# H-DFT in three chunks of 128 channels instead of four of 96, with its shuffles cut finer

## The chip, the cores and the metric

The kernel runs on one core of a Trainium2 chip. The metric is the device time of one execution in microseconds; the kernel before took 2114.35 us (median of 3 runs, 2111.57 to 2119.02).

## What is computed

A MetaFormer block on x of shape (4, 64, 64, 384), channels last. First a spectral token mixer with a residual, then a feed-forward block with a residual:

```python
def _L0_conv_ref(x, w1, b1, w2, b2):                 # nb = 8 blocks of bs = 48 channels
    xf = jnp.fft.rfft2(x, axes=(1, 2), norm='ortho')  # (B, 64, 33, 384), complex
    o1 = gelu(block-diagonal complex 48x48 product with w1, plus b1)   # real and imaginary part
    o2 = softshrink(block-diagonal complex product with w2, plus b2, 0.01)
    return jnp.fft.irfft2(o2, s=(H, W), axes=(1, 2), norm='ortho')

x = x + _L0_conv_ref(_ln_c(x), ...)
t = t + gelu(_ln_t(t) @ in_weight.T + in_bias) @ out_weight.T        # 384 -> 1536 -> 384
```

## The kernel before

**Tiling.** Tokens go in 32 batches of 512, eight to an image. The transforms are matmuls with DFT matrices: the W-DFT per batch, then, per group of four frequencies along W (eight groups to an image, 32 in all), the H-DFT, layer 1, layer 2 and the inverse H transform; the inverse W transform is again per batch and adds the residual. The Nyquist column of an image has steps of its own with the image's first group. Most matmuls are three half-precision products each (high by high, high by low, low by high; `product`, L1129).

**H-DFT and shuffle.** `hdft` (L1138) takes one chunk of channels of a group: per chunk four frequencies by three products, 12 matmuls, with the channels as the stationary side and the 128 columns of the DFT matrix (real and imaginary part) moving. `CCH` is 4 chunks of `PAIR` = 96 channels, two weight blocks of 48 each; `KT` is 3. ScalarE writes the high half into `gf` (`hdft_out`, L985), VectorE the low half (`hdft_low`, L814). Layer 1 wants, for each block of 48 channels, the real parts on partitions 0 to 47 and the imaginary parts on 48 to 95 of `l1in`. `shuffle` (L521) moves them there with DMAs on the queue of SyncE (SP below): two shuffles per group, each after two chunks, each of four DMAs of 96 KB (real or imaginary, first or second block of the chunks). `l1` (L1155) takes two blocks per part, four parts, and waits for the shuffle of its half.

**Staging.** A prologue (`PRO`) runs the W-DFT and the groups of image 0. Then 32 batches of feed-forward work follow, each of 12 steps `m`; a step has a half tile of 9 matmuls into the hidden layer (`mm_up`, L1272) and a half tile of 12 matmuls back (`mm_down`, L1288). Behind each half tile is a slot, 768 in all, and the frequency work of images 1 to 3 is put into the slots of the first 24 batches.

**The planner.** `slots` (L211) fills them. Per batch some items stand at given places (`fixed`, L143): the loads, the inverse W transform in two parts, the statistics, the transposes `XT` of the activations. Of the other TensorE items one is taken per slot: the first that is ready, W-DFT before all, then by image, then the oldest group, then the latest stage (`STAGES`). `after` (L169) lists what an item waits for and by how many slots; in `[(SH, n, q // 2, 2)]` layer 1 stands two slots or more behind its shuffle. `PACE_W` and `PACE_G` (L162) open the W-DFT of each batch and the groups of each image at a first slot and then every so many slots. In one slot, items without TensorE go in the order fixed, columns load, x load, shuffle, Nyquist shuffle, stores, and the transposes come behind the TensorE item. A TensorE item has one of three PSUM banks, or two of them where it is paired.

**Queues.** Every engine runs its items in the planner's order. SP issues all DMAs of the slots, and its waits stand in that order too. The columns load of group g + 2 (two DMAs, 768 KB) comes when group g has run its last H-DFT part, in the same slot as that group's last shuffle and ahead of it.

Of the kernel before, what the change touches and what calls it, by code (L numbers as in the profile page):

```python
# [13 lines left out]
P = 128  # L14
# [121 lines left out]
    return out  # L136


def uses(kind):
    return 2 if kind in PAIRED else 1  # L140

# [17 lines left out]
    return out  # L159


PACE_W = {1: (0, 3), 2: (168, 6), 3: (310, 9)}  # L162
PACE_G = {1: (24, 14), 2: (200, 18), 3: (376, 20)}
STAGES = (IH, NL2, L2, NL1, L1, NHD, HD)
EARLY = (CL, XL, SH, NSH, YS, VS, LO, NLO)
# [3 lines left out]
def after(kind, n, q):  # L169

    img = n * PER_IMG
    if kind == XL:
        return [(WD, n - XBUF, 1, 1)]
    if kind == ST:
        return [(XL, n, 0, 3)]
    if kind == NM:
        return [(ST, n, 0, 2)]
    if kind == WD:
        return [(NM, n, 0, 1), (YS, n - 2, 0, 1), (YS, n - 1, 0, 0)] if q == 0 else [(WD, n, 0, 1)]
    if kind == YS:  # L180
        return [(WD, n, 1, 2)]
    if kind == CL:
        return [(CL, n - 1, 0, 1), (HD, n - 2, 3, 1)] + [(NHD, (n - 2) // PER_IMG, 0, 1)] * nyq(n - 2) + [(YS, n + PER_IMG - 1, 0, 2)] * nyq(n)
    if kind == HD:
        return [(HD, n, q - 1, 1), (CL, n, 0, 3), (SH, n - 1, q // 2, 2), (HD, n - 1, 3, 1)]
    if kind == SH:
        return [(HD, n, 2 * q + 1, 1), (L1, n - 1, 2 * q + 1, 1)]
    if kind == L1:
        return [(L1, n, q - 1, 1), (SH, n, q // 2, 2), (LO, n, q - 2, 0), (LO, n - 1, 2 + q, 0), (L1, n - 1, 3, 1)]
    if kind == LO:  # L190
        return [(L1, n, q, 1), (L2, n - 1, q // 2 * 2 + 1, 1)]
    if kind == L2:
        return [(L2, n, q - 1, 1), (LO, n, q // 2 * 2 + 1, 2), (IH, n - 1, q % 2, 1), (L2, n - 1, 3, 1)] + [
                    (NL2, (n - 1) // PER_IMG, q, 1)] * (nyq(n - 1) and q < 2)
    if kind == IH:
        return [(IH, n, 0, 1)] * q + [(L2, n, 2 + q, 2), (VS, n - 1, q, 2), (IH, n - 1, 1, 1)] + [
            (NL2, n // PER_IMG, 1, 2)] * nyq(n)
    if kind == VS:
        return [(IH, n, q, 1)]
    if kind == NHD:  # L200
        return [(HD, img, 3, 1)]
    if kind == NSH:
        return [(NHD, n, 0, 1)]
    if kind == NL1:
        return [(NSH, n, 0, 2)]
    if kind == NLO:
        return [(NL1, n, 0, 1)]
    return [(NLO, n, 0, 2), (L2, img, 2 + q, 1)] + [(NL2, n, 0, 1)] * q


def slots():  # L211
    keys = sorted((n, m, half) for n in range(NBATCH) for m in range(MT) for half in range(2))
    at = {key: [] for key in keys}
    for n in range(NBATCH):
        for place, items in fixed(n).items():
            at[(n,) + place] += [i for i in items if i[0] != XT]
    todo, opens = {}, {}
    for b in range(1, B):
        for i in range(PER_IMG):
            n = b * PER_IMG + i  # L220
            for kind, parts in ((XL, 1), (ST, 1), (NM, 1), (WD, 2), (YS, 1), (CL, 1), (HD, 4), (SH, 2), (L1, 4), (LO, 4),
                                (L2, 4), (IH, 2), (VS, 2)):
                for q in range(parts):
                    todo[kind, n, q] = b
            opens[WD, n, 0] = PACE_W[b][0] + i * PACE_W[b][1]
            opens[HD, n, 0] = PACE_G[b][0] + i * PACE_G[b][1]
        for kind, parts in ((NHD, 1), (NSH, 1), (NL1, 1), (NLO, 1), (NL2, 2)):
            for q in range(parts):
                todo[kind, b, q] = b
    for item in prologue():  # L230
        todo.pop(item, None)
    put = {}
    paired = False
    for p, key in enumerate(keys):
        def ready(item):
            return p >= opens.get(item, 0) and all(
                pred[0:3] not in todo and p >= put.get(pred[0:3], -99) + pred[3] for pred in after(*item))

        def take(kinds):
            for item in sorted(i for i in todo if i[0] in kinds and ready(i)):  # L240
                at[key] += [item]
                put[item] = p
                del todo[item]

        for kind in EARLY:
            take([kind])
        was, paired = paired, any(i[0] in PAIRED for i in at[key])
        pick = [i for i in todo if i[0] in ON_PE and not paired and ready(i) and not (i[0] in PAIRED and was)]
        if pick:
            best = min(pick, key=lambda i: (i[0] != WD, todo[i], i[1] if i[0] in (IH, L2, L1, HD) else i[1] * PER_IMG,  # L250
                                            STAGES.index(i[0]) if i[0] in STAGES else 0, i[2]))
            at[key] += [best]
# [41 lines left out]
def metaformer(nc, x, w1, b1, w2, b2, w_in, b_in, w_out, dft, dft16, signs, ones, out):  # L294
# [24 lines left out]
    with ExitStack() as ctx:  # L319
# [50 lines left out]

        cols_sb = sb("cols", [P, 2, UG, 2 * C], F16)
        gf = sb("gf", [P, CCH, 2, 2, FQ], F16)
        l1in = sb("l1in", [P, NB, 2, FQ], F16)
        o1 = sb("o1", [P, 2, 2 * FQ])
        l2in = sb("l2in", [P, 2, NB, FQ], F16)
# [55 lines left out]
        s1_stats, s1_mv, s1_vpe, s1_rstd, s1_norm = (sem(n) for n in (  # L431
            "s1_stats", "s1_mv", "s1_vpe", "s1_rstd", "s1_norm"))
        wdft_done, y_hi, y_evac = sem("wdft_done"), sem("y_hi"), sem("y_evac")
        cols_in, l1_in = sems("cols_in"), sems("l1_in")
        v_stored, v_head = sems("v_stored"), sems("v_head")
        hdft_done, g_hi, g_evac = sem("hdft_done"), sem("g_hi"), sem("g_evac")
        o1_hi, o1_lo, nyq_g_hi, nyq_o1_hi, nyq_o1_lo = (sem(n) for n in (
# [34 lines left out]
        def _(sp):  # L472
# [35 lines left out]
            def load_cols(g):  # L508

                if nyq(g):  # L510
                    for p in range(2):
                        sp.wait_ge(y_stored[p], y_stores(g + PER_IMG - 2 + p))
                held = g - 2
                if held >= 0:
                    sp.wait_ge(hdft_done, (held + 1) * CCH)
                    if nyq(held):
                        sp.wait_ge(nyq_hdft_done, held // PER_IMG + 1)
                for th in range(2):
                    sp.dma_start(cols_of(g)[th::2], spectrum_cols(g, th)).then_inc(cols_in[g % 2], DMA)  # L519

            def shuffle(g, half):  # L521
# [4 lines left out]
                for r in range(2):  # L526
                    for j in range(2):
                        blocks = slice(4 * half + j, 4 * half + j + 3, 2)
                        sp.dma_start(l1in[r * BS:(r + 1) * BS, blocks],  # L529
                                     gf[j * BS:(j + 1) * BS, 2 * half:2 * half + 2, r]).then_inc(l1_in[half], DMA)  # L530

            def nyq_shuffle(i):
                sp.wait_ge(nyq_g_evac, i + 1)
# [70 lines left out]
            def work(i):  # L604
# [107 lines left out]
        def _(dve):  # L712
# [99 lines left out]
                dve.tensor_scalar(down[:, 1:2], down[:, 1:2], pow2[:, 2:3], None, ALU.mult).then_inc(scales_ready, 1)  # L812

            def hdft_low(g, q, bk):  # L814
                dve.wait_ge(g_hi, g * CCH + q + 1)
                hi, lo = (gf[0:PAIR, q, :, i] for i in range(2))
                dve.scalar_tensor_tensor(lo, bk[0:PAIR, :].rearrange("p (r f) -> p r f", r=2), G_SCALE, hi, ALU.mult, ALU.subtract).then_inc(g_evac, 1)  # L817

            def o1_low(g, q):
                dve.wait_ge(o1_hi, g * 4 + q + 1)  # L820
# [140 lines left out]
        def _(act):  # L961
# [21 lines left out]
                act.dma_start(bin_sb[:, :], b_in.rearrange("(m p) -> p m", p=P)).then_inc(bias_in, DMA)  # L983

            def hdft_out(g, q, bk):  # L985
                if g >= 1:
                    act.wait_ge(l1_in[q // 2], g * 4 * DMA)
                act.wait_ge(hdft_done, g * CCH + q + 1)
                act.activation(gf[0:PAIR, q, :, 0], bk[0:PAIR, :].rearrange("p (r f) -> p r f", r=2), ACT.Copy,  # L989
                               scale=G_SCALE).then_inc(g_hi, 1)  # L990

            def l1_gelu(g, q, bk):
# [122 lines left out]
        def _(pe):  # L1115
# [22 lines left out]
            def hdft(g, q, bk):  # L1138
                if q == 0:
                    pe.wait_ge(cols_in[g % 2], cols_loads(g))  # L1140
                cols2 = cols_of(g).rearrange("p u (s c) -> p u s c", s=2)
                out_u = bk[0:PAIR, :].rearrange("p (r u k) -> p u r k", r=2, u=UG)
                for u in range(UG):
                    dft_h = h_fwd_dc if u == 0 and nyq(g) else h_fwd
                    mm = product(out_u[:, u], cols2[:, u, :, q * PAIR:(q + 1) * PAIR],
                                 dft_h.rearrange("p s (r k) -> p s r k", r=2))
                mm.then_inc(hdft_done, 1)

# [6 lines left out]
            def l1(g, q, bk):  # L1155
                if g == 0 and q == 0:
                    pe.wait_ge(small_w_ready, 2)
                    pe.wait_ge(ones_in, N_ONES * DMA)
                pe.wait_ge(l1_in[q // 2], (g + 1) * 4 * DMA)
                for b in (2 * q, 2 * q + 1):  # L1160
                    mm = product(bk[0:PAIR, b % 2 * FQ:(b % 2 + 1) * FQ], w1_b[:, :, b], l1in[0:PAIR + 1, b])
                mm.then_inc(l1_done, 1)
# [58 lines left out]
            def emptied(kind, n, part):  # L1221
# [1 line left out]
                if kind == WD:  # L1223
                    pe.wait_ge(y_evac, n * TPB + part + 1)
                if kind == HD:
                    pe.wait_ge(g_evac, n * CCH + part + 1)
                if kind == L1:
                    pe.wait_ge(l1_act, n * 4 + part + 1)
                if kind == L2:
# [156 lines left out]
```

## Time and profile before

| | us |
|---|---|
| median of 3 runs | 2114.35 (2111.57 to 2119.02) |
| profiled execution | 2120.57 |
| its span, first to last instruction | 2118.8 |
| TensorE busy (PE) | 2005.5 |
| VectorE busy (DVE) | 1190.2 |
| ScalarE busy (ACT) | 856.1 |
| GpSimd busy (POOL) | 168.2 |

Times in the profile are in microseconds from the first instruction. PE stands for matmuls, PEld for the loads of their stationary side, which overlap them, SPq for the instructions with which SyncE issues DMAs. The ends of matmuls are modelled, so the time that a run of matmuls costs is read from start to start.

### The profile page before, as it was taken

What the parts mean: (1) busy time and instruction counts of PE and PEld (TensorE: products, weight loads), DVE (VectorE), ACT (ScalarE), POOL (GpSimd) and SP (SyncE); (2) the same over time, 40 slices, a digit from 0 to 9 for tenths busy, and PEclk for the clock granted to TensorE, in tenths of its full rate; (3) what the DMA queues carried; (4) which work ended last, traced back from release to release, by engine and by line L of the source; (5) the groups of instructions that cost most, each with busy time, mean ns of one, the idle gap of its engine ahead of it and who ended that gap; (6) DMA issues with size and microseconds to landing.
All of it is one profiled execution on the core that took longest, in us unless ns stands there. A gap on an engine that the chain in (4) does not pass through costs nothing.

```text
span 2118.8 us, 34479 instructions
## 1 busy us (share of the span) xinstructions
PE 2005.5 (95%) x13732; PEld 1117.8 (53%) x13732; DVE 1190.2 (56%) x2370; ACT 856.1 (40%) x1417; POOL 168.2 (8%) x293
## 2 busy tenths in 40 slices
PE   4695899999999999999999999999999999999999
PEld 1573345555565446556555456555555545555554
DVE  6576675555555675455566555555445444545543
ACT  6385554444343444344455334444344222222221
POOL 2144220000000120000011000000000000000000
PEclk8698999999999999999999999999999999999999
DMA  7854463333333563244343344332333222222320
GB/s 250 235 173 146 153 209 102 110 98 98 99 105 103 160 188 92 90 127 113 105 142 120 105 120 124 90 98 88 98 92 90 60 60 61 60 60 60 77 59 30
DMA packets 236380, 235.66 MB, mean 111 GB/s; under 512 B 118184, under 2 KB 227898, under 8 KB 236220
## 3 DMA queue, kind: packets, MB, share of 16 engines
q1 hardware_dynamic: 234596, 233.43, 38.3%
q8 instruction: 109, 1.79, 0.3%
q14 instruction: 51, 0.42, 0.1%
q10 hardware_dynamic: 1624, 0.03, 0.0%
HBM read 106.79 MB, written 75.50 MB: 86 GB/s over the span
## 4 chain that ended last, share of the span: by engine, by line
PE 83%; DMA 4%; SPq 4%; DVE 4%; ACT 2%; issue 2%; POOL 1%; DVEq 0%; ACTq 0%; POOLq 0%
PE bank L1284 33%; PE bank L1296 32%; PE bank L1132 9%; PE bank L1196 4%; PE bank L1122 4%; DMA l1in<-gf 2%; SPq L529 2%; ACT stage_x L967 1%; DMA region_in<-x3s 1%; DVE stats L725 1%; SPq L597 1%; SPq L519 1%; DVE y L774 1%; DMA spectrum_w<-y 0%; POOL rstd L652 0%
## 5 line engine op out<-in xcount | busy, mean ns | idle before, releaser
L1296 PE MATMUL bank<-wout_hi,region_out 128*128 128x384 f16 x3072 | 814.6, 327 | 1.8 <-DVE x L903 1.8
L1284 PE MATMUL bank<-region_in,win_hi 128*128 128x512 f16 x2304 | 689.4, 381 | 19.9 <-DMA region_in<-x3s 17.9
L1106 ACT ACTIVATE region_out<-bank,bin_sb,down 128x512 f32<-128x512 f32 x384 | 298.1, 776 | 771.3 <-PE bank L1284 768.7
L1296 PE MATMUL bank<-wout_lo,region_out 128*128 128x384 f16 x1536 | 501.6, 327 | 0.0
L1296 PEld LDWEIGHTS bank<-wout_hi,region_out 128*128 128x128 f16 x3072 | 300.6, 98 | 270.4 <-issue 74.3
L1284 PE MATMUL bank<-region_in,win_lo 128*128 128x512 f16 x1152 | 438.2, 380 | 0.0
L894 DVE TENSOR_SCALAR region_out<-region_out,up 128x512 f16<-128x512 f32 x384 | 184.0, 479 | 301.8 <-ACT region_out L1106 301.7
L1284 PEld LDWEIGHTS bank<-region_in,win_hi 128*128 128x128 f16 x2304 | 217.3, 98 | 244.6 <-issue 30.0
L896 DVE SCALAR_TENSOR_TENSOR region_out<-region_out,up 128x512 f16<-128x512 f32 x384 | 288.5, 751 | 13.7
L1296 PEld LDWEIGHTS bank<-wout_lo,region_out 128*128 128x128 f16 x1536 | 150.7, 98 | 90.4 <-issue 0.9
L1284 PEld LDWEIGHTS bank<-region_in,win_lo 128*128 128x128 f16 x1152 | 112.9, 98 | 137.4 <-issue 2.3
L822 DVE SCALAR_TENSOR_TENSOR l2in<-o,sinv,l2in 96x512 f16<-96x512 f32 x128 | 100.0, 782 | 140.6 <-ACT l2in L1002 137.7
L817 DVE SCALAR_TENSOR_TENSOR gf<-bank,gf 96x512 f16<-96x512 f32 x128 | 87.5, 684 | 114.6 <-ACT gf L989 114.4
L861 DVE TENSOR_TENSOR x<-bank,x 128x384 f32<-128x384 f32 x128 | 65.4, 552 | 140.9 <-PE bank L1122 140.9
L1132 PE MATMUL bank<-mats,cols 128*96 128x128 f16 x1584 | 115.2, 226 | 15.2 <-DMA cols<-spectrum_w 15.2
L1132 PEld LDWEIGHTS bank<-mats,cols 128*96 128x96 f16 x1584 | 109.4, 129 | 37.7 <-issue 21.8
L996 ACT ACTIVATE o<-bank,l_down 96x512 f32<-96x512 f32 x128 | 86.3, 679 | 99.7 <-PE bank L1132 92.0
L662 POOL TENSOR_TENSOR vpe<-mv,row 128x4 f32<-128x4 f32 x32 | 6.8, 212 | 1453.3 <-DVE mv L871 1453.3
L840 DVE SCALAR_TENSOR_TENSOR z<-bank,lam,relu 128x384 f32<-128x384 f32 x128 | 78.0, 613 | 75.4 <-ACT relu L1011 75.2
L1132 PE MATMUL bank<-l1in,w 97*96 97x256 f16 x768 | 103.6, 274 | 16.8 <-DMA l1in<-gf 16.5
L989 ACT ACTIVATE gf<-bank 96x512 f16<-96x512 f32 x128 | 75.2, 589 | 106.1 <-PE bank L1132 100.8
L1011 ACT ACTIVATE relu<-bank,lam 128x384 f32<-128x384 f32 x128 | 72.8, 577 | 95.9 <-PE bank L1132 95.4
(92 smaller groups left out, 1542.6 us busy)
## 6 DMA issues: line engine op xcount, KB each, us to landing
x<-x_dram SPq DMA_DIRECT2D x34, 768.0 KB, 4.7
spectrum_w<-y SPq DMA_DIRECT2D x32, 768.0 KB, 5.4
cols<-spectrum_w SPq DMA_DIRECT2D x64, 384.0 KB, 4.4
l1in<-gf SPq DMA_DIRECT2D x256, 96.0 KB, 2.6
out_dram<-x SPq DMA_DIRECT2D x32, 768.0 KB, 3.6
inverse_h<-y SPq DMA_DIRECT2D x62, 384.0 KB
region_in<-inverse_h SPq DMA_DIRECT2D x62, 384.0 KB
stage_x<-x_dram SPq DMA_DIRECT2D x29, 768.0 KB, 5.6
```

The lines of the kernel that those rows point to most:

```text
L817: dve.scalar_tensor_tensor(lo, bk[0:PAIR, :].rearrange("p (r f) -> p r f", r=2), G_SCALE, hi, ALU.mult, ALU.subtract).then_inc(g_evac, 1)
L822: dve.scalar_tensor_tensor(lo, o1[0:PAIR, q % 2].rearrange("p (n f) -> p n f", n=2), sinv[0:PAIR, 0:1], hi, ALU.mult, ALU.subtract).then_i ...
L840: dve.scalar_tensor_tensor(z[:, m, hb * 4 * PAIR:(hb + 1) * 4 * PAIR], bk[:, 0:4 * PAIR], lam[:, 0:1], relu[:, q % 2], ALU.add, ALU.min).t ...
L894: dve.tensor_scalar(h16[i][:, 0], h32[i], up[:, 2:3], None, ALU.mult).then_inc(h_hi, 1)
L896: dve.scalar_tensor_tensor(h16[i][:, 1], h32[i], up[:, 2:3], h16[i][:, 0], ALU.mult, ALU.subtract).then_inc(h_lo, 1)
L996: act.activation(o1[0:PAIR, q % 2], bk[0:PAIR, :], ACT.Gelu, scale=l1_down[0:PAIR, :]).then_inc(l1_act, 1)
L1106: act.activation(h32[m % HBUF], bank[0][:, 0:NT], ACT.Gelu, bias=bin_sb[:, m:m + 1], scale=down[:, 0:1]).then_inc(gelu_done, 1)
L1122: pe.matmul(banks[h2][to, 0:C], mat[rows, rows], src(th, h2)[rows], start=True, stop=True, tile_position=(h2 * HT, th * HT)).then_inc(done, 1)
L1132: mm = pe.matmul(dst, a[:, sa], b[:, sb], start=i == 0, stop=i == 2)
L1196: mm = pe.matmul(banks[du][:, 0:C].rearrange("p (n c) -> p n c", n=NB), mat[rows, r], z4[rows, r], start=r == 0, stop=last, tile_position= ...
L1284: mm = pe.matmul(bank[0][:, 0:NT].rearrange("p (t n) -> p t n", t=TPB), w[:, k, hid], xa[:, s, :, k], start=(i == 0), stop=(i == last))
L1296: mm = pe.matmul(bank[2 + t][:, 0:C], h16[m % HBUF][:, s, t * P:(t + 1) * P], w[:, m], start=(m == 0 and part == 0), stop=(m == MT - 1 and ...
```

## The change

In the slots the H-DFT takes three chunks of 128 channels; the prologue keeps its four of 96. A chunk of 128 doesn't end at a block's edge, so the new shuffles cut the blocks: `SHUFFLES` lists per chunk the block, the first row in the chunk, the first row in the block and the size, each done for the real and the imaginary part, 6, 8 and 6 DMAs. Each shuffle stands in the slot after its chunk, layer 1 three slots or more behind the shuffle that it needs (`SHUFFLE_FOR_L1`). The shuffles of the slots count on three semaphores of their own. The W-DFT of images 2 and 3 gets other paces.

```diff
+def hdfts(g):
+
+    return CCH if g < PER_IMG else KT
+
+
+def hdft_count(g, q):
+
+    return g * CCH + q + 1 if g < PER_IMG else PER_IMG * CCH + (g - PER_IMG) * KT + q + 1
+
+
+SHUFFLES = (((0, 0, 0, BS), (1, BS, 0, BS), (2, 2 * BS, 0, 32)),
+            ((2, 0, 32, 16), (3, 16, 0, BS), (4, 64, 0, BS), (5, 112, 0, 16)),
+            ((5, 0, 16, 32), (6, 32, 0, BS), (7, 80, 0, BS)))
+SHUFFLE_FOR_L1 = (0, 1, 2, 2)
...
-PACE_W = {1: (0, 3), 2: (168, 6), 3: (310, 9)}
+PACE_W = {1: (0, 3), 2: (140, 8), 3: (300, 9)}
...
     if kind == HD:
-        return [(HD, n, q - 1, 1), (CL, n, 0, 3), (SH, n - 1, q // 2, 2), (HD, n - 1, 3, 1)]
+        return [(HD, n, q - 1, 1), (CL, n, 0, 3), (SH, n - 1, q, 2), (HD, n - 1, KT - 1, 1)]
     if kind == SH:
-        return [(HD, n, 2 * q + 1, 1), (L1, n - 1, 2 * q + 1, 1)]
+        return [(HD, n, q, 1), (L1, n - 1, q + 1, 1)]
     if kind == L1:
-        return [(L1, n, q - 1, 1), (SH, n, q // 2, 2), (LO, n, q - 2, 0), (LO, n - 1, 2 + q, 0), (L1, n - 1, 3, 1)]
+        return [(L1, n, q - 1, 1), (SH, n, SHUFFLE_FOR_L1[q], 3), (LO, n, q - 2, 0), (LO, n - 1, 2 + q, 0), (L1, n - 1, 3, 1)]
...
+            def slot_shuffle(g, c):
+
+                sp.wait_ge(g_evac, hdft_count(g, c))
+                sp.wait_ge(l1_done, (g - 1) * CCH + c + 2)
+                for r in range(2):
+                    for b, at, to, size in SHUFFLES[c]:
+                        sp.dma_start(l1in[r * BS + to:r * BS + to + size, b],
+                                     gf[at:at + size, c, r]).then_inc(l1_slot_in[c], DMA)
...
             def hdft_out(g, q, bk):
-                if g >= 1:
+                if 1 <= g <= PER_IMG:
                     act.wait_ge(l1_in[q // 2], g * 4 * DMA)
-                act.wait_ge(hdft_done, g * CCH + q + 1)
-                act.activation(gf[0:PAIR, q, :, 0], bk[0:PAIR, :].rearrange("p (r f) -> p r f", r=2), ACT.Copy,
+                if g > PER_IMG:
+                    act.wait_ge(l1_slot_in[q], (g - PER_IMG) * 2 * len(SHUFFLES[q]) * DMA)
+                act.wait_ge(hdft_done, hdft_count(g, q))
+                width = gf_width[hdfts(g)]
+                act.activation(gf[0:width, q, :, 0], bk[0:width, :].rearrange("p (r f) -> p r f", r=2), ACT.Copy,
                                scale=G_SCALE).then_inc(g_hi, 1)
...
-                    mm = product(out_u[:, u], cols2[:, u, :, q * PAIR:(q + 1) * PAIR],
+                    mm = product(out_u[:, u], cols2[:, u, :, q * width:(q + 1) * width],
...
-                pe.wait_ge(l1_in[q // 2], (g + 1) * 4 * DMA)
+                if g < PER_IMG:
+                    pe.wait_ge(l1_in[q // 2], (g + 1) * 4 * DMA)
+                else:
+                    c = SHUFFLE_FOR_L1[q]
+                    pe.wait_ge(l1_slot_in[c], (g - PER_IMG + 1) * 2 * len(SHUFFLES[c]) * DMA)
```

What is left out follows from these: `hdft_low` writes `width` partitions, and counts of H-DFT parts go through `hdft_count`.

## Rows read from the trace of the kernel before

**Rows 1.** The page: busy time and share, granted clock in 40 slices, final chain.

```profile
PE 2005.5 (95%) x13732; PEld 1117.8 (53%) x13732; DVE 1190.2 (56%) x2370; ACT 856.1 (40%) x1417; POOL 168.2 (8%) x293
PEclk8698999999999999999999999999999999999999
...
PE 83%; DMA 4%; SPq 4%; DVE 4%; ACT 2%; issue 2%; POOL 1%; DVEq 0%; ACTq 0%; POOLq 0%
```

**Rows 2.** Busy time by stretch: from:to and length, each engine, PEclk, DMA share, GB/s.

```profile
213.00:1640.00 1427.00, 1401.19 (x9792) 780.44 (x9793) 816.30 (x1630) 626.46 (x1036) 85.05 (x157) 1.00 0.40 116
1640.00:2119.00 479.00, 471.66 (x2594) 241.94 (x2592) 231.54 (x452) 104.80 (x152) 12.64 (x27) 1.00 0.23 58
```

**Rows 3.** Waits of PE from 205 us: who for whom, total us, times, longest.

```profile
PE bank L1284 <- DMA region_in<-x3s: 17.9, 4, 12.9
PE bank L1132 <- DMA l1in<-gf: 13.0, 10, 2.5
...
PE bank L1132 <- DMA nyq_l1in<-nyq_g: 2.7, 1, 2.7
```

**Rows 4.** Groups by form: first from 213 to 1640 us, then two from 450 us.

```profile
L1132 PE MATMUL bank<-mats,cols 128*96 128x128 f16 x1188 | 82.9, 220 | 0.0
...
L1132 PEld LDWEIGHTS bank<-mats,cols 128*96 128x96 f16 x1020 | 68.3, 123 | 12.6 <-issue 0.3
...
L1132 PEld LDWEIGHTS bank<-w,l2in 97*128 97x128 f16 x1008 | 52.2, 98 | 14.6 <-DVE gf L817 0.3
```

**Rows 5.** Timeline of PE: start, us, instruction; an H-DFT part and a layer 2 part.

```profile
858.70 0.83 PE L1132 MATMUL bank<-mats,cols 128*96 128x128 f16 x12
859.37 0.33 PE L1296 MATMUL bank<-wout_hi,region_out 128*128 128x384 f16 x1
...
861.32 0.68 PE L1132 MATMUL bank<-w,l2in 97*128 97x96 f16 x12
861.83 0.60 PE L1284 MATMUL bank<-region_in,win_hi 128*128 128x512 f16 x2
```

**Rows 6.** Timeline of all engines behind the same H-DFT part.

```profile
859.63 0.59 ACT L989 ACTIVATE gf<-bank 96x512 f16<-96x512 f32 x1
...
860.25 0.69 DVE L817 SCALAR_TENSOR_TENSOR gf<-bank,gf 96x512 f16<-96x512 f32 x1 [2.66 <-ACT gf L989]
...
861.00 3.34 SPq L529 DMA_DIRECT2D l1in<-gf  x4
```

**Rows 7.** DMA lines alone: ns min/median/max, times; landing of L529, then of L538.

```profile
L529 SPq DMA_DIRECT2D l1in<-gf x256: 582/601/2014, 64.4 to 1604.1; - x128
DMA to landing us min/median/max: 2.1/2.6/10.3
...
L573 SPq DMA_DIRECT2D region_in<-inverse_h x56: 455/598/1307, 407.6 to 2011.8; - x56
...
L573 SPq DMA_DIRECT2D region_in<-inverse_h x2: 353/363/373, 179.7 to 180.1; - x2
...
L549 SPq DMA_DIRECT2D inverse_h<-y x4: 272/318/357, 182.5 to 184.3; - x4
...
DMA to landing us min/median/max: 2.0/3.1/4.1
```

**Rows 8.** Timelines of SP, then of PE, around a group of image 3.

```profile
1480.07 3.72 SPq L597 DMA_TRANSPOSE region_in<-x3s  x2
...
1490.33 1.30 SPq L519 DMA_DIRECT2D cols<-spectrum_w  x2
1491.72 2.62 SPq L529 DMA_DIRECT2D l1in<-gf  x4
...
1481.55 0.83 PE L1132 MATMUL bank<-mats,cols 128*96 128x128 f16 x12
1484.17 0.83 PE L1132 MATMUL bank<-mats,cols 128*96 128x128 f16 x12
...
1499.77 1.35 PE L1132 MATMUL bank<-l1in,w 97*96 97x256 f16 x6 [2.38 <-DMA l1in<-gf]
```

More of the change, by code:

```diff
@@ L182, in after @@
     if kind == CL:
-        return [(CL, n - 1, 0, 1), (HD, n - 2, 3, 1)] + [(NHD, (n - 2) // PER_IMG, 0, 1)] * nyq(n - 2) + [(YS, n + PER_IMG - 1, 0, 2)] * nyq(n)
+        return [(CL, n - 1, 0, 1), (HD, n - 2, KT - 1, 1)] + [(NHD, (n - 2) // PER_IMG, 0, 1)] * nyq(n - 2) + [(YS, n + PER_IMG - 1, 0, 2)] * nyq(n)
     if kind == HD:
-        return [(HD, n, q - 1, 1), (CL, n, 0, 3), (SH, n - 1, q // 2, 2), (HD, n - 1, 3, 1)]
+        return [(HD, n, q - 1, 1), (CL, n, 0, 3), (SH, n - 1, q, 2), (HD, n - 1, KT - 1, 1)]
     if kind == SH:
-        return [(HD, n, 2 * q + 1, 1), (L1, n - 1, 2 * q + 1, 1)]
+        return [(HD, n, q, 1), (L1, n - 1, q + 1, 1)]
     if kind == L1:
-        return [(L1, n, q - 1, 1), (SH, n, q // 2, 2), (LO, n, q - 2, 0), (LO, n - 1, 2 + q, 0), (L1, n - 1, 3, 1)]
+        return [(L1, n, q - 1, 1), (SH, n, SHUFFLE_FOR_L1[q], 3), (LO, n, q - 2, 0), (LO, n - 1, 2 + q, 0), (L1, n - 1, 3, 1)]
     if kind == LO:
@@ L200, in after @@
     if kind == NHD:
-        return [(HD, img, 3, 1)]
+        return [(HD, img, KT - 1, 1)]
     if kind == NSH:
@@ L220, in slots @@
             n = b * PER_IMG + i
-            for kind, parts in ((XL, 1), (ST, 1), (NM, 1), (WD, 2), (YS, 1), (CL, 1), (HD, 4), (SH, 2), (L1, 4), (LO, 4),
+            for kind, parts in ((XL, 1), (ST, 1), (NM, 1), (WD, 2), (YS, 1), (CL, 1), (HD, KT), (SH, KT), (L1, 4), (LO, 4),
                                 (L2, 4), (IH, 2), (VS, 2)):
@@ L372, in metaformer @@
         gf = sb("gf", [P, CCH, 2, 2, FQ], F16)
+        gf_width = {CCH: PAIR, KT: P}
         l1in = sb("l1in", [P, NB, 2, FQ], F16)
@@ L433, in metaformer @@
         wdft_done, y_hi, y_evac = sem("wdft_done"), sem("y_hi"), sem("y_evac")
-        cols_in, l1_in = sems("cols_in"), sems("l1_in")
+        cols_in, l1_in, l1_slot_in = sems("cols_in"), sems("l1_in"), sems("l1_slot_in", KT)
         v_stored, v_head = sems("v_stored"), sems("v_head")
@@ L514, in load_cols @@
                 if held >= 0:
-                    sp.wait_ge(hdft_done, (held + 1) * CCH)
+                    sp.wait_ge(hdft_done, hdft_count(held, hdfts(held) - 1))
                     if nyq(held):
@@ L610, in work @@
                     load_cols(i.n)
-                if i.kind == SH:
+                if i.kind == SH and i.n < PER_IMG:
                     shuffle(i.n, i.part)
+                if i.kind == SH and i.n >= PER_IMG:
+                    slot_shuffle(i.n, i.part)
                 if i.kind == NSH:
@@ L814, in hdft_low @@
             def hdft_low(g, q, bk):
-                dve.wait_ge(g_hi, g * CCH + q + 1)
-                hi, lo = (gf[0:PAIR, q, :, i] for i in range(2))
-                dve.scalar_tensor_tensor(lo, bk[0:PAIR, :].rearrange("p (r f) -> p r f", r=2), G_SCALE, hi, ALU.mult, ALU.subtract).then_inc(g_evac, 1)
+                dve.wait_ge(g_hi, hdft_count(g, q))
+                width = gf_width[hdfts(g)]
+                hi, lo = (gf[0:width, q, :, i] for i in range(2))
+                dve.scalar_tensor_tensor(lo, bk[0:width, :].rearrange("p (r f) -> p r f", r=2), G_SCALE, hi, ALU.mult, ALU.subtract).then_inc(g_evac, 1)
             def o1_low(g, q):
@@ L985, in hdft_out @@
             def hdft_out(g, q, bk):
-                if g >= 1:
+                if 1 <= g <= PER_IMG:
                     act.wait_ge(l1_in[q // 2], g * 4 * DMA)
-                act.wait_ge(hdft_done, g * CCH + q + 1)
-                act.activation(gf[0:PAIR, q, :, 0], bk[0:PAIR, :].rearrange("p (r f) -> p r f", r=2), ACT.Copy,
+                if g > PER_IMG:
+                    act.wait_ge(l1_slot_in[q], (g - PER_IMG) * 2 * len(SHUFFLES[q]) * DMA)
+                act.wait_ge(hdft_done, hdft_count(g, q))
+                width = gf_width[hdfts(g)]
+                act.activation(gf[0:width, q, :, 0], bk[0:width, :].rearrange("p (r f) -> p r f", r=2), ACT.Copy,
                                scale=G_SCALE).then_inc(g_hi, 1)
@@ L1141, in hdft @@
                 cols2 = cols_of(g).rearrange("p u (s c) -> p u s c", s=2)
-                out_u = bk[0:PAIR, :].rearrange("p (r u k) -> p u r k", r=2, u=UG)
+                width = gf_width[hdfts(g)]
+                out_u = bk[0:width, :].rearrange("p (r u k) -> p u r k", r=2, u=UG)
                 for u in range(UG):
                     dft_h = h_fwd_dc if u == 0 and nyq(g) else h_fwd
-                    mm = product(out_u[:, u], cols2[:, u, :, q * PAIR:(q + 1) * PAIR],
+                    mm = product(out_u[:, u], cols2[:, u, :, q * width:(q + 1) * width],
                                  dft_h.rearrange("p s (r k) -> p s r k", r=2))
@@ L1225, in emptied @@
                 if kind == HD:
-                    pe.wait_ge(g_evac, n * CCH + part + 1)
+                    pe.wait_ge(g_evac, hdft_count(n, part))
                 if kind == L1:
```

## The prediction

> **What bounds the kernel now.** I read the page first: TensorE is busy 95% of the span and its granted clock stands at 9 tenths or more from the eighth of forty slices on; the chain that ended last is 83% TensorE, and DMA and SP's queue together are 8% of it [rows 1]. Then the stretches [rows 2]: the slots, in which the frequency work of images 1 to 3 runs between the half tiles of the feed-forward matmuls, last from 213 to 1640 us, and in them TensorE idles 1427.0 - 1401.2 = 25.8 us; the last eight batches (1640 to 2119) have no such work and are not touched. So in the slots time is the number of TensorE instructions times their pace, plus waits that can be named. The table of waits [rows 3] names them: 13.0 us in ten waits of layer 1 for the shuffle DMAs (l1in<-gf), 2.7 us in one wait of Nyquist layer 1 for its shuffle, and 17.9 us for the transposed activations, 12.9 of it once at the start of the first batch. Everything else on TensorE is back to back.
>
> **What is removed from TensorE.** The timeline [rows 5] gives the price of a part: an H-DFT part starts at 858.70 and the matmuls behind it at 859.37, so 12 matmuls take 0.67 us, 55.8 ns each. In the slots there are 24 groups with four parts (24 x 48 = 1152 of the 1188 matmuls of this form; the other 36 are the three Nyquist parts, which stay as they are) [rows 4]. Three parts of 128 channels instead of four of 96 leave the moving side at 128 columns and the count at 36 a group. One part less a group is 24 x 0.67 = 16.1 us, all on the path that ends last. Does a wider stationary side cost more? The weight load of 96 columns takes 123 ns, that of 128 columns in layer 2 takes 98 ns [rows 4], and layer 2, with 128-column loads and only 96 moving columns, runs 12 matmuls in 861.83 - 861.32 = 0.51 us, 42.5 ns each [rows 5], under 55.8. So loads do not pace the part, and I keep 0.67 us.
>
> The Trainium skill (TensorE: Matmul & The Clock Gate, Back-to-back issue gap) puts a sustained stream of load and matmul pairs at N = 128 at about 81 ns a matmul; by that the removed 288 matmuls would be worth 23 us. The row says 55.8 ns, and the sum stays at 16.1.
>
> **Evacuation** goes from four to three instructions a group on ScalarE and on VectorE, same free size. Each engine is idle more than 40% of the slots [rows 2], so I count this at nothing; if ScalarE were the bound, 24 instructions of 0.59 us [rows 6] would be worth 14 us. What counts is its latency: matmuls at 858.70, ScalarE at 859.63, VectorE done at 860.94, first shuffle DMA at 861.00 [rows 5, 6], so 2.3 us from the start of a part to its first shuffle DMA.
>
> **What is added: twelve DMAs a group on SP.** SP issues the shuffles in order with everything else it carries. Four shuffle DMAs in a row take 2.62 us [rows 8], a pitch of about 0.645 us, and the instruction itself takes 601 ns [rows 7]. The last of an undisturbed shuffle lands 2.1 us or more after its issue [rows 7]. Bytes are the same. A group now needs 6 + 8 + 6 DMAs instead of 4 + 4. No row shows a DMA of the new shapes: one block of 1 KB in each of 48, 32 or 16 partitions. The nearest rows disagree: 601 ns for 48 partitions with two blocks, 598 ns for 64 partitions with one run, but 363 ns for 56 partitions with one run and 318 ns for 8 [rows 7]. So the pitch lies between about 0.40 (0.36 plus the 0.045 between instructions) and 0.645 us.
>
> The rule against the change is in the Trainium skill (DMA: Bandwidth & Descriptors, Rules for kernel authors): coalesce many small transfers, since under 64 KB one pays mostly overhead. The old DMAs move 96 KB, the new ones 16 to 48. The landing rows agree that size is not the price; whether the issue is, the next paragraph weighs from rows.
>
> **Where the added issue shows.** I laid out the order by hand from the planner's rules. A group with no older work beside it runs its parts in three successive half tiles, leaves one free, and starts layer 1 in the fourth, since shuffles now stand three half tiles ahead of it. A half tile of feed-forward matmuls is 1.95 us (859.37 to 861.32), with an H-DFT part 2.62 [rows 5]. From the start of the first part, parts run at 0, 2.6 and 5.2 us, layer 1 at 9.8, 12.4 and 15.0. SP has the 20 shuffle DMAs and, ahead of the third shuffle, the two column loads of the group after next, 22 issues in a row from 2.3 us on. The last lands at 2.3 + 21p + 2.2 for a pitch p: 12.9 us at 0.40, 18.0 us at 0.645. Layer 1 wants it at 15.0, so **p = 0.50 us is the point** from which this group waits, 3.0 us at 0.645 (1.7 us in the last two groups, which have no column load to issue). In the first group of an image the Nyquist part now falls into the free half tile; its shuffle stands behind all twenty DMAs and the column loads, lands at 2.3 + 25p + 3.1 (median landing of its DMAs [rows 7]), and its layer 1 wants it at 15.7: nothing at 0.40, 5.8 us at 0.645. Where older groups fill the gaps (nearly all of image 1, half of the rest) the parts lie 5 us apart and SP keeps up. I find three Nyquist groups, three isolated groups with a column load, two without, and one where the transposes (3.7 us of SP in [rows 8]) get between two shuffles (about 5.5 us): 3 x 5.8 + 3 x 3.0 + 2 x 1.7 + 5.5 = 35, with 3 us for the rest 38 us. If the eight short DMAs of a group (16 and 32 partitions) take 0.40 and the twelve of 48 partitions 0.645, a group is 2.0 us shorter and the sum is some 19 us.
>
> **What the longer lead gives back.** The old waits sit almost all at the second shuffle of a group, behind its column load. In [rows 8] parts run from 1481.55 in steps of 2.62 us, the column load is issued at 1490.33, the shuffle at 1491.72, and layer 1 starts at 1499.77 after 2.38 us of waiting: this last DMA landed late behind the column load, not 2.2 us after its issue. These waits, 13.0 + 2.7 = 15.7 us [rows 3], go with the old arrangement; all that comes in their place is in the sums above.
>
> **The sum.** -16.1 (matmuls) - 15.7 (old waits) + new waits. For these I take the mixed pitch, because three of the four rows near the short DMAs lie near 0.35 us or at the 48-partition row for the long ones, so 19 us, and 6 us for shuffles that land late behind bulk loads as in [rows 8], which the hand layout leaves out: 25. That is -6.8, or -7 us. The profiled execution took 2120.57 us (span 2118.8 and 1.8 around it), 6.2 above the median of the runs; the sum is a difference and I apply it to the median: 2114.35 - 7 = **2107 us**. The new paces of the W-DFT move SyncE's and TensorE's work earlier without adding any; I count them at zero, and allow 5 us either way at the image boundaries, where three waits for the transposes make up the other 5.0 us of [rows 3].
>
> **Rivals.** (1) *Everything is hidden.* One run per partition is what makes an issue cheap, p is near 0.40, and both the matmuls and the old waits are gain: -16.1 - 15.7 + 3 = -29, 2085 us. For it: the 363 ns row. Against: 64 partitions with one run still take 598 ns. (2) *Slower: SP's issue becomes the bound of the isolated groups.* All twenty DMAs cost 0.645 us, past the 0.50 point, layer 1 waits 38 us by the layout and 4 to 10 more behind bulk loads: +10 to +16, about 2127 us; without these 2120. For it: every shuffle DMA so far took 601 ns at the median. Against: short DMAs of 8 and 56 partitions are cheap. (3) *The change doesn't do what it says on TensorE*: a 128-column part with 128 moving columns runs at a slower pace, so that three cost as much as four. That takes back the 16.1: 2123 us. Layer 2's 42.5 ns speaks against it.
>
> **How the numbers follow.** Forecast (2100 to 2114) 0.45, rival 1 (2083 to 2092) 0.22, rival 2 (2117 to 2130) 0.28, rival 3 0.05. The measurement can tell about 0.3%, 6.3 us. Faster by more than that: rival 1 and a little over half of the forecast's case, 0.47. Within: the rest of that case and the low end of rival 2, 0.27. Slower: 0.26. Both signs have weight, so the range runs from 2084 to 2128; the forecast's own is 2100 to 2114.
>
> **What the profile would show.** The H-DFT form at 128 columns with 864 matmuls in the slots beside the Nyquist ones, still about 0.67 us a part. The median duration of the shuffle DMA: near 0.36 for rival 1, near 0.60 for rival 2, and two values for the forecast. The waits of layer 1 for l1in<-gf: under 5 us for rival 1, 20 to 28 with the Nyquist ones for the forecast, 40 or more for rival 2, and they should sit at groups whose parts follow each other without a gap, most of them in images 2 and 3. I am wrong if layer 1's waits fall although issues take 0.60 us (the order then has more room than I laid out), or if the transposes become a wait of more than 10 us.

## The result and the profile after

The changed kernel takes 2148.11 us (median of 5 runs, 2142.62 to 2150.04) where the kernel before takes 2116.98 (5 runs, 2111.57 to 2121.47): 1.0141 times as long, 95% interval 1.0124 to 1.0159. The forecast was 2107 and the range ended at 2128. The profiled execution is the median one, 2148.11 us, with a span of 2146.3. The ratio is one of means; the medians lie 31.1 us apart, the two profiled executions 27.5 us.

From the page of the changed kernel, busy time and chain, against [rows 1]:

```profile
PE 2001.7 (93%) x13444; PEld 1106.1 (52%) x13444; DVE 1175.2 (55%) x2346; ACT 842.9 (39%) x1393; POOL 166.1 (8%) x293
...
PE 80%; SPq 7%; DMA 4%; DVE 4%; ACT 2%; issue 2%; POOL 1%; DVEq 0%; ACTq 0%; POOLq 0%
```

TensorE runs 288 matmuls fewer (13732 - 13444), and yet the span is 27.5 us longer. In the chain SP's queue goes from 4% to 7%. The table of TensorE's waits from 205 us on, which answers to [rows 3], and the line of the new shuffle DMAs (duration in ns and time to landing in us, each min/median/max), which answers to [rows 7]:

```profile
PE bank L1164 <- DMA l1in<-gf: 24.6, 14, 6.3
PE bank L1321 <- DMA region_in<-x3s: 20.4, 6, 12.9
PE bank L1164 <- DMA nyq_l1in<-nyq_g: 17.0, 3, 6.1
```

```profile
L555 SPq DMA_DIRECT2D l1in<-gf x480: 503/592/1970, 319.2 to 1633.3; - x160
...
DMA to landing us min/median/max: 1.7/2.0/5.0
```

Waits for shuffles are 24.6 + 17.0 = 41.6 us, where they were 15.7. A DMA of the new shape takes SP 592 ns, hardly less than the 601 before, and taken one by one the median is 592 ns for 16, for 32 and for 48 partitions, from start to start 634 ns for each. Only the landing is shorter, 2.0 us for 2.6.

The parts themselves, by form in the slots, then two of them and the Nyquist part behind them (128*96) on TensorE's timeline:

```profile
L1164 PE MATMUL bank<-mats,cols 128*128 128x128 f16 x864 | 60.0, 219 | 0.0
...
L1164 PEld LDWEIGHTS bank<-mats,cols 128*128 128x128 f16 x864 | 54.3, 98 | 13.1
```

```profile
315.87 0.83 PE L1164 MATMUL bank<-mats,cols 128*128 128x128 f16 x12
318.49 0.83 PE L1164 MATMUL bank<-mats,cols 128*128 128x128 f16 x12
321.10 0.83 PE L1164 MATMUL bank<-mats,cols 128*96 128x128 f16 x12
```

From part to part it is 2.62 us as before, so the part still takes 0.67 us, with loads of 98 ns for 123. The 16.1 us are there.

What the prediction lacked is seen at the first group of image 2. SP's timeline, TensorE's, and the busy time and granted clock (the third figure from the right) of three stretches there (the first line holds seventeen of the group's twenty shuffle DMAs):

```profile
767.63 10.76 SPq L555 DMA_DIRECT2D l1in<-gf  x17
778.49 1.33 SPq L536 DMA_DIRECT2D cols<-spectrum_w  x2
779.92 2.62 SPq L564 DMA_DIRECT2D nyq_l1in<-nyq_g  x4
782.59 3.36 SPq L623 DMA_TRANSPOSE region_in<-x3s  x2
```

```profile
773.04 0.82 PE L1164 MATMUL bank<-l1in,w 97*96 97x256 f16 x6
775.94 0.83 PE L1164 MATMUL bank<-l1in,w 97*96 97x256 f16 x6
784.84 2.10 PE L1164 MATMUL bank<-nyq_l1in,w 97*96 97x64 f16 x24 [6.12 <-DMA nyq_l1in<-nyq_g]
790.57 1.19 PE L1164 MATMUL bank<-l1in,w 97*96 97x256 f16 x6
```

```profile
770.00:781.00 11.00, 8.59 (x60) 5.27 (x58) 7.35 (x16) 6.34 (x11) 0.48 (x2) 1.00 0.26 68
781.00:791.30 10.30, 6.46 (x37) 4.03 (x38) 0.53 (x1) 1.17 (x2) 0.00 (x0) 0.50 0.97 230
791.30:800.00 8.70, 8.70 (x72) 5.60 (x71) 4.94 (x8) 4.71 (x8) 0.00 (x0) 1.00 0.01 2
```

SP issues the shuffle DMAs, the column load and the Nyquist shuffle without a pause; Nyquist layer 1 waits 6.12 us for the last of them. While it waits the granted clock goes to 0.50, the 1.2 GHz level, and TensorE works 6.46 us at that level before it is back at 2.4 GHz. Matmuls with 512 moving columns, 379 ns in the stretch before, are 631 ns at the lower one. So the wait costs itself and about 3.2 us more. From the second batch on the trace has nine such stretches with 39.4 us of work in them, three with 10.2 us in the kernel before (busy time in slices of 0.1 us, by the granted clock of each); about half of the work is the loss, 19.7 against 5.1 us. The four waits of more than 4.7 us all have such a stretch, and so have five of the six between 2.2 and 2.8 us; the one of 2.64 us at 1526.98 has none. In the kernel before three of six waits of that length have one. The Trainium skill (TensorE: Matmul & The Clock Gate, Part 1: The HAM clock gate) says that TensorE falls to the lower clock when it idles and returns to the full one under work; the trace agrees, 0.50 in the later part of the wait of 6.12 us and behind it.

The account by rows: -16.1 (matmuls) + 25.9 (41.6 - 15.7, waits for shuffles) + 2.5 (20.4 - 17.9, transposes) - 1.4 (5.6 - 7.0, all other waits of the two tables) + 14.6 (lower clock) = +25.5 us; the feed-forward matmuls start at 214.94 instead of 213.46 us, 1.5 us later, which makes 27.0. The span grew by 27.5.

### The profile page after: what moved, and what is told of

Read it like the earlier page. It is cut to its first block, busy times and chain, and to the rows that moved or that the text cites. A ratio compares the mean times of both kernels' runs of the same rounds, so it can differ in the third digit from the quotient of the medians.

```text
span 2146.3 us, 34143 instructions
## 1 busy us (share of the span) xinstructions
PE 2001.7 (93%) x13444; PEld 1106.1 (52%) x13444; DVE 1175.2 (55%) x2346; ACT 842.9 (39%) x1393; POOL 166.1 (8%) x293
## 4 chain that ended last, share of the span: by engine, by line
PE 80%; SPq 7%; DMA 4%; DVE 4%; ACT 2%; issue 2%; POOL 1%; DVEq 0%; ACTq 0%; POOLq 0%
PE bank L1321 32%; PE bank L1333 32%; PE bank L1164 8%; SPq L555 5%; PE bank L1233 4%; PE bank L1154 4%; DMA region_in<-x3s 1%; DMA l1in<-gf 1%; ACT stage_x L996 1%; DVE gf L846 1%; DVE y L802 1%; DVE stats L753 1%; SPq L536 1%; SPq L623 1%; DMA stage_x<-x_dram 0%
## 5 line engine op out<-in xcount | busy, mean ns | idle before, releaser
L1321 PE MATMUL bank<-region_in,win_hi 128*128 128x512 f16 x2304 | 693.6, 383 | 21.9 <-DMA region_in<-x3s 20.4
L1321 PEld LDWEIGHTS bank<-region_in,win_hi 128*128 128x128 f16 x2304 | 219.1, 99 | 253.8 <-issue 36.9
L846 DVE SCALAR_TENSOR_TENSOR gf<-bank,gf 128x512 f16<-128x512 f32 (+1 forms) x104 | 71.3, 686 | 108.0 <-ACT gf L1021 107.8
L1164 PEld LDWEIGHTS bank<-l1in,w 97*96 97x96 f16 x768 | 87.5, 127 | 49.6 <-issue 38.6
L1233 PE MATMUL bank<-z,mats 64*128 64x384 f32 x512 | 103.1, 523 | 6.1 <-DVE z L869 6.0
L1164 PE MATMUL bank<-mats,cols 128*128 128x128 f16 (+1 forms) x1296 | 94.7, 227 | 12.8 <-DMA cols<-spectrum_w 12.8
```

Of the source, the lines that this page charges most:

```text
L846: dve.scalar_tensor_tensor(lo, bk[0:width, :].rearrange("p (r f) -> p r f", r=2), G_SCALE, hi, ALU.mult, ALU.subtract).then_inc(g_evac, 1)
L1164: mm = pe.matmul(dst, a[:, sa], b[:, sb], start=i == 0, stop=i == 2)
L1233: mm = pe.matmul(banks[du][:, 0:C].rearrange("p (n c) -> p n c", n=NB), mat[rows, r], z4[rows, r], start=r == 0, stop=last, tile_position= ...
L1321: mm = pe.matmul(bank[0][:, 0:NT].rearrange("p (t n) -> p t n", t=TPB), w[:, k, hid], xa[:, s, :, k], start=(i == 0), stop=(i == last))
```

## Experiments

The theory after the result: SP's serial issue is what layer 1 waits for, and long waits cost more than themselves through the clock. The rivals: the new paces of the W-DFT; the landing of many small DMAs or of the bulk transfers beside them, whoever issues them; the wide parts themselves. Ratios are to the kernel before on the same chip, with 95% intervals.

**The old paces back in the changed kernel.**

```diff
-PACE_W = {1: (0, 3), 2: (140, 8), 3: (300, 9)}
+PACE_W = {1: (0, 3), 2: (168, 6), 3: (310, 9)}
```

> The changed kernel with the W-DFT paces of the kernel before. Theory (SP's issue of 20 shuffle DMAs at 0.634 us each makes layer 1 wait in groups whose parts stand in successive half tiles; waits near 5 us also halve TensorE's clock for 3 to 10 us): with the old paces the groups of image 2 are crowded again, so the waits at 924 to 938 and 1020 to 1030 us of the changed kernel (some 14 us with the slow clock) go, those of the three Nyquist shuffles and of image 3 stay: 2130 to 2138 us. Rival (the new paces are the cause of the loss as a whole): back at 2117 or below. Rival (paces do nothing): 2148.

2134.93 us, 1.0067 (1.0047 to 1.0086). TensorE's waits in this kernel, from 205 us on: layer 1's fall from 24.6 to 15.8 us, those of Nyquist layer 1 stay.

```profile
PE bank L1321 <- DMA region_in<-x3s: 18.9, 8, 11.8
PE bank L1164 <- DMA nyq_l1in<-nyq_g: 17.5, 3, 6.9
PE bank L1164 <- DMA l1in<-gf: 15.8, 12, 2.6
```

So the paces carry some 13 us of the loss by the medians (2148.11 - 2134.93), 16 us by the ratios. Laid out by hand from the planner's rules, the first H-DFT part of image 2 comes 14 half tiles earlier with the new paces (half tile 205, not 219), while the sixth group begins at 290 for 291. So the groups stand further apart. The sixth then runs its parts in three successive half tiles and its layer 1 in four (294 to 297), and waits 4.3 us; in the fourth, transposes and a column load come between the second and the third shuffle, and it waits 6.7. With the old paces layer 1 of image 2 waits 0.9 us in all. The prediction had set the paces at zero. Without them the kernel still loses 0.67%, so they aren't the whole cause.

**Longer leads in the changed kernel.**

```diff
-        return [(L1, n, q - 1, 1), (SH, n, SHUFFLE_FOR_L1[q], 3), (LO, n, q - 2, 0), (LO, n - 1, 2 + q, 0), (L1, n - 1, 3, 1)]
+        return [(L1, n, q - 1, 1), (SH, n, SHUFFLE_FOR_L1[q], 5), (LO, n, q - 2, 0), (LO, n - 1, 2 + q, 0), (L1, n - 1, 3, 1)]
...
-        return [(NSH, n, 0, 2)]
+        return [(NSH, n, 0, 5)]
```

> The changed kernel with layer 1 five half tiles behind its shuffle instead of three, and Nyquist layer 1 five behind its shuffle instead of two; all DMAs stay. Theory: issue stays at 0.634 us a DMA but nobody waits for it, so 41.6 us of waits fall under 10 and the 14 us of slow clock go: 2092 to 2104 us, below the kernel before by about the 16 us of removed matmuls. Rival (the 128-wide parts or the number of DMAs cost time by themselves, whoever waits): 2130 us or more.

2110.0 us, 0.9948 (0.9929 to 0.9967), 6 us above what was expected. No wait for a shuffle is left, but another wait has grown. TensorE's waits in this kernel, and SP's timeline in image 1:

```profile
PE bank L1321 <- DMA region_in<-x3s: 34.9, 8, 11.8
PE bank L1154 <- ACT stage_x L996: 2.8, 1, 2.8
```

```profile
322.83 13.41 SPq L555 DMA_DIRECT2D l1in<-gf  x20
336.34 1.33 SPq L536 DMA_DIRECT2D cols<-spectrum_w  x2
337.76 2.62 SPq L564 DMA_DIRECT2D nyq_l1in<-nyq_g  x4
340.43 3.37 SPq L623 DMA_TRANSPOSE region_in<-x3s  x2
```

The transposes of the activations stand behind the same row of DMAs. It fits that the waits of layer 1, which held TensorE back, hid this before; now the next batch waits for them.

**One lead longer in the kernel before.**

```diff
-        return [(L1, n, q - 1, 1), (SH, n, q // 2, 2), (LO, n, q - 2, 0), (LO, n - 1, 2 + q, 0), (L1, n - 1, 3, 1)]
+        return [(L1, n, q - 1, 1), (SH, n, q // 2, 3), (LO, n, q - 2, 0), (LO, n - 1, 2 + q, 0), (L1, n - 1, 3, 1)]
...
-        return [(NSH, n, 0, 2)]
+        return [(NSH, n, 0, 3)]
```

> The kernel before with one thing of the change alone: layer 1 three half tiles behind its shuffle instead of two, Nyquist layer 1 also three. Theory: the 15.7 us of waits of the kernel before fall to 3 to 5, its eight DMAs a group being issued in time: 2100 to 2108 us. Rival (waits for shuffles are set by bulk transfers and come back wherever layer 1 stands): 2114 to 2118.

2112.1 us, 0.9958 (0.9943 to 0.9973): the lead alone is a gain, smaller than expected. 6.5 us of waits for shuffles are left where there were 15.7, in TensorE's waits from 205 us on:

```profile
PE bank L1132 <- DMA nyq_l1in<-nyq_g: 4.2, 1, 4.2
...
PE bank L1132 <- DMA l1in<-gf: 2.3, 2, 1.8
```

**Finer DMAs in the kernel before.**

```diff
+                        for c in range(2):
+                            sp.dma_start(l1in[r * BS:(r + 1) * BS, 4 * half + 2 * c + j],
+                                         gf[j * BS:(j + 1) * BS, 2 * half + c, r]).then_inc(l1_in[half], DMA)
```

> The kernel before, its four chunks of 96 and its order, with one thing alone: in the slots every shuffle DMA is cut in two, one block each, 16 a group instead of 8, same bytes. Theory (issue pitch on SP): each shuffle lands some 2 us later, the ten waits of layer 1 grow by that and others join: 35 to 50 us of waits instead of 15.7, 2135 to 2155 us. Rival (the bytes or bulk transfers set the landing, not the number of DMAs): 2114 to 2120.

2153.77 us, 1.0154 (1.0136 to 1.0171): as much loss as the whole change, with no other part of it, and inside what was expected. The waits of this kernel:

```profile
PE bank L1141 <- DMA l1in<-gf: 33.8, 23, 3.6
PE bank L1293 <- DMA region_in<-x3s: 17.6, 4, 12.8
PE bank L1141 <- DMA nyq_l1in<-nyq_g: 3.1, 2, 2.6
```

Same bytes, same chunks, same order; the number of DMAs alone took the waits from 15.7 to 36.9 us. The rule of the Trainium skill that the prediction weighed (DMA: Bandwidth & Descriptors, Rules for kernel authors) points the right way: the same bytes in twice as many transfers cost more. What each transfer pays here is SP's time, 0.634 us from start to start for 48 KB, and the 96 KB of the kernel before paid 0.646, so no run shows a change at 64 KB.

**Half of the shuffle DMAs on GpSimd's queue.** The changed kernel; the imaginary parts' ten DMAs a group, with semaphores of their own, wait for the same counts on GpSimd.

```diff
-                for r in range(2):
+                for r in range(1):
                     for b, at, to, size in SHUFFLES[c]:
                         sp.dma_start(l1in[r * BS + to:r * BS + to + size, b],
                                     gf[at:at + size, c, r]).then_inc(l1_slot_in[c], DMA)
...
+                pool.wait_ge(g_evac, hdft_count(g, c))
+                pool.wait_ge(l1_done, (g - 1) * CCH + c + 2)
+                for b, at, to, size in SHUFFLES[c]:
+                    pool.dma_start(l1in[BS + to:BS + to + size, b], gf[at:at + size, c, 1]).then_inc(l1_pool_in[c], DMA)
```

> The changed kernel, layer 1 three half tiles behind as there; the ten shuffle DMAs a group for the imaginary parts are issued by GpSimd's queue, the ten for the real parts by SP. Same 20 DMAs, same bytes, same engines that move them. Theory (the serial issue on SP is what layer 1 waits for): SP's row is half as long, the pitch over both queues about 0.32 us if GpSimd issues as fast, under the 0.50 us point: waits of layer 1 and Nyquist layer 1 fall from 41.6 to under 10, 2095 to 2112 us. If GpSimd needs more than 1 us a DMA, part of the waits stays: up to 2130. Rival (landing of many small DMAs, whoever issues them): waits stay near 40, 2145 us or more.

2098.15 us, 0.9893 (0.9876 to 0.9911). The same twenty DMAs and the same leads; the waits, and GpSimd's line (240 DMAs of 528 ns in the mean, 504 at the median):

```profile
PE bank L1333 <- DMA region_in<-x3s: 16.4, 4, 11.8
PE bank L1175 <- issue: 6.2, 2, 5.0
PE bank L1175 <- DMA nyq_l1in<-nyq_g: 5.1, 2, 3.7
...
PE bank L1175 <- DMA l1in<-gf: 1.1, 2, 0.6
```

```profile
L709 POOL DMA_DIRECT2D l1in<-gf x240 | 125.2, 528 | 597.0 <-DVE gf L856 588.6 <-issue 4.8 <-PE bank L1175 3.5
```

The table puts 5.1 + 1.1 us down to shuffles. The 6.2 us called issue are waits of layer 1 as well, in two parts that have to wait for both queues. The longer one is in the fourth group of image 2; SP's timeline, then TensorE's:

```profile
901.28 2.42 SPq L556 DMA_DIRECT2D l1in<-gf  x4
903.75 3.71 SPq L624 DMA_TRANSPOSE region_in<-x3s  x2
907.50 1.58 SPq L537 DMA_DIRECT2D cols<-spectrum_w  x2
909.19 1.85 SPq L556 DMA_DIRECT2D l1in<-gf  x3
```

```profile
914.79 1.49 PE L1175 MATMUL bank<-l1in,w 97*96 97x256 f16 x6 [4.97 <-issue]
```

The last of SP's three DMAs starts at 910.45 and lands 4.2 us later, just before layer 1 starts; GpSimd's half had landed 6 us before. So the waits for shuffles are 12.4 us instead of 41.6, a little above the 10 expected, and the longest of them is one that a second queue can't take away: SP's half stands behind the transposes and the column load. What shrank is the serial issue, not the landing: from issue to landing the DMAs take 2.3 us at the median on SP and 2.2 on GpSimd, where they took 2.0. This decides between the theory and the rival on landings. The Trainium skill (DMA: Bandwidth & Descriptors, Issuing engines are not separate DMA queues) says that issuing from several engines saves the sequencer's time alone; here that time was what TensorE waited for, and the saving is 50 us against the changed kernel (2148.11 - 2098.15; 2.5% by the ratios).

**The Nyquist lead alone.** The changed kernel with `(NSH, n, 0, 5)` instead of `(NSH, n, 0, 2)`.

> The changed kernel with one thing: Nyquist layer 1 stands five half tiles behind its shuffle instead of two; layer 1 as in the change. Theory: the three waits for the Nyquist shuffle (17.0 us) go and with them the half clock behind them (8 of the 18.5 us that it costs), but the transposes that stand behind that shuffle on SP become a wait in the batches after groups 8 and 24, 8 us each as with the long leads: net 10 to 20 us below the changed kernel, 2128 to 2140. Rival (the Nyquist wait hides others, so that nothing is gained): 2146 or more.

2133.05 us, 1.0061 (1.0040 to 1.0082), inside what was expected: the 17.0 us are gone from the waits, while layer 1 waits 28.4 us, 3.8 more than before, and the transposes are waited for 27.1 us, 6.7 more. The work at the lower clock is 25.9 us in seven stretches instead of 39.4 in nine.

**Long leads, and the Nyquist part later.** Leads of five and four, and

```diff
     if kind == NHD:
-        return [(HD, img, KT - 1, 1)]
+        return [(HD, img, KT - 1, 8)]
```

> The long leads (layer 1 five half tiles behind its shuffle, Nyquist layer 1 four) and the Nyquist H-DFT eight half tiles or more behind the last H-DFT part, so that its shuffle no longer stands between the twenty shuffle DMAs and the transposes. Theory: the waits for shuffles stay gone, the wait for the transposes falls from 34.9 to about 20 us as SP reaches them earlier: 2092 to 2102 us. Rival (the transposes wait for something else than SP's row): 2108 to 2112 as with the long leads alone.

2094.63 us, 0.9880 (0.9859 to 0.9901). The wait for the transposes falls from 34.9 to 25.2 us, less than expected. Its two long pieces behind the Nyquist groups of images 1 and 3 go from 7.5 and 7.8 to 1.6 and 4.5 us, so there it was SP's row that they waited in; the first batch's 12 to 13 us are in every kernel.

**Both reliefs.** Half the DMAs on GpSimd's queue, and leads of four for layer 1 and Nyquist layer 1.

> Half the shuffle DMAs on GpSimd's queue and leads of four half tiles for layer 1 and Nyquist layer 1. Theory: no waits for shuffles, and the transposes find SP's row shorter (wait 17 to 22 us): 2088 to 2100 us, the removed matmuls and the old waits both gained. Rival (GpSimd's issue is slow or holds up VectorE): 2110 or more.

2086.23 us, 0.9844 (0.9819 to 0.9869), 2 us below what was expected, and 2088.10, 0.9856 (0.9841 to 0.9870), beside the kernel of the next experiment. One wait for a shuffle is left in its table, again under issue: the same part of the fourth group of image 2, behind the transposes:

```profile
PE bank L1333 <- DMA region_in<-x3s: 18.4, 5, 12.7
PE bank L1165 <- ACT stage_x L1006: 2.8, 1, 2.8
PE bank L1175 <- issue: 2.4, 1, 2.4
PE bank L1333 <- ACT region_out L1149: 2.2, 4, 0.9
```

**The same relief for four chunks of 96.** First with leads of three.

> The kernel before (four chunks of 96, eight shuffle DMAs a group), with the same relief that took the waits from the changed kernel: the four DMAs a group for the imaginary parts on GpSimd's queue, layer 1 and Nyquist layer 1 three half tiles behind their shuffles. Theory: its waits for shuffles go as well (under 3 us), so the kernel with half of the shuffles on GpSimd and leads of four, which took 0.9844 of the kernel before, is left with the removed matmuls alone as its advantage: this one takes 16 to 20 us more than that, 2100 to 2107 us. Rival (the 128-wide parts give nothing, the relief gave it all): 2083 to 2092 us.

2119.85 us, 0.9992 (0.9975 to 1.0009), 13 us above what was expected. Its profiled execution took 2112.16 us and has 7.6 us of waits for shuffles left (4.1, 1.6 and one of 1.9 under issue); its ten executions lie between 2110.53 and 2123.90, and why most lie above the profiled one stays open. So with leads of four:

> The four chunks of 96 with the imaginary half of the shuffles on GpSimd's queue and layer 1 and Nyquist layer 1 four half tiles behind, as in the changed kernel that took 0.9844 of the kernel before (leads of three had left 5.7 us of waits for shuffles and 2.9 us of slow clock). Theory: no wait for a shuffle is left on either side, so the two differ by the 16.1 us of removed matmuls and up to 4 us of other waits: ratio to the kernel before 0.991 to 0.996. Rival (three chunks give more or less than the matmuls removed): the two differ by under 10 or over 24 us.

2106.83 us, 0.9949 (0.9934 to 0.9964), with 1.5 us of waits for shuffles. Beside it, on the same chip, three chunks of 128:

> The three chunks of 128 with half of the shuffles on GpSimd's queue and leads of four, beside the same with four chunks of 96, on the same chip. Theory: ratio to the kernel before 0.982 to 0.987, 16 to 20 us under the four chunks. Rival: nearer than 10 us to them.

2088.10 us. The two differ by 18.7 us, and so do their profiled spans: 16.1 for the matmuls removed, 2.0 for TensorE's waits (27.7 against 25.7), 1.8 because the slots start earlier (213.49, not 215.32), less 1.5 for the lower clock, 18.4 in all. They also differ in the paces and in the number of DMAs, but with 1.5 and 2.4 us of waits for shuffles left these have little to act on.

## Why the prediction was wrong, point by point

*What bounds the kernel*, and **the matmuls**, -16.1 us: right. Three chunks run at 0.67 us a part, and with nearly all waits for shuffles out of the way the two ways of chunking differ by 18.7 us, 16.1 of it from this term. The Trainium skill (TensorE: Matmul & The Clock Gate, Back-to-back issue gap) with its 81 ns a matmul would have made 23 us; the parts of the changed kernel keep to the row's 55.8 ns.

**The order by hand**: right, group by group. Of the 24.6 us of layer 1, 10.5 are in the three isolated groups with a column load (9.0 by hand), 3.7 in the two without (3.4), 6.7 in the one with the transposes between its shuffles (5.5), and 3.7 in the first groups of images 1 and 3 (3 for the rest). Nyquist layer 1 was to wait 5.8 us at the full pitch in three groups and waited 17.0 us in all. Two rows of a group of image 3 without a column load, which was to wait 1.7:

```profile
1575.91 0.83 PE L1164 MATMUL bank<-l1in,w 97*96 97x256 f16 x6 [0.72 <-DMA l1in<-gf]
1579.92 0.83 PE L1164 MATMUL bank<-l1in,w 97*96 97x256 f16 x6 [1.24 <-DMA l1in<-gf]
```

The 38 us of the layout at 0.645 us a DMA stand against 41.6 measured.

**The pitch is the step that failed.** I took 0.40 us for the eight short DMAs of a group, from rows of 56 and 8 partitions [rows 7], though two of the four rows weighed there stood at 0.60. That made 19 us by the layout, with 6 for late landings 25 us of new waits, where 41.6 came: 16.6 us too few. Every shape took 0.634 us from start to start, which puts an isolated group 21 x 0.134 = 2.8 us past the 0.50 us point. The cheap rows were a load and a store of HBM, two and four DMAs, while the two rows of copies between SBUF tiles stood near 0.60 at 96 and at 48 KB (601 ns for L529, and 614 for the Nyquist shuffle, L538); I held partitions nearer than memories. The memories can't be all of it, as 64 partitions loaded by the same line as the 56 took 598 ns; what made those rows cheap stays open.

**A term was missing: TensorE's clock.** No wait was priced beyond its own length; the lower clock behind the waits took 14.6 us more. It could be read before: in [rows 8] the layer 1 part behind the wait of 2.38 us lasts 1.35 us, where others last 0.83. The pitch and this term are 31.2 of the 34.3 us between the sum of -6.8 and the 27.5 by which the span grew, in about equal shares; either one alone would have left the sum inside the range, at some 2124 or 2122 us.

**The old waits**, -15.7 us: in part. In the kernel before the longer lead alone took 9.2 of them; in the changed kernel no run tells old from new, as the sixth group of image 2 and the fifth to the seventh of image 3 wait in both. **The paces**, zero: no, as the run with the old ones shows. They space the groups out, which makes an isolated one of the sixth of image 2, and put the transposes between the shuffles of the fourth.

**The rivals.** Slower by SP's issue (0.28) is what happened, by its place and its point; its price, 2127 us, lacked the clock. Without the 14.6 us of the lower clock the measured 2148 would be some 2134. That the many DMAs would be hidden, or that wide parts would not pay, is refuted.

## What to carry to other kernels

Cost a DMA by its issue before its bytes: where a consumer stands a fixed distance behind a row of DMAs on one queue, number of DMAs times pitch against that distance decides, and the same bytes in twice as many DMAs cost as much as this whole change. Take the price from rows with the same two memories before those with the same number of partitions; here that would have given 0.60. When a wait on TensorE becomes some microseconds long, look at the granted clock behind it, and when it is removed, look at what else stood in the same queue: here the transposes were next.

## What the runs showed of the hardware

SP's time for an SBUF to SBUF DMA didn't depend on its size: 592 ns at the median for 16, 48 and 32 KB, 601 ns for 96 KB. GpSimd's DMAs of the same shapes show 504 ns, and a second queue beside SP's took the waits from 41.6 to 12.4 us. One wait of 6.12 us took TensorE from 2.4 to 1.2 GHz, with 6.46 us of work at the lower clock.
